# An expert block whose f16 remainders move from GpSimd to VectorE, with the weight split spread over three engines

## The chip, the cores and the metric

The kernel runs on all 8 cores of one Trainium2 chip. Each core works on one sequence of 375 frames and exchanges nothing with the others. The metric is the device time of one execution in microseconds, taken on the slowest core. TensorE (PE in the profile) multiplies; VectorE (DVE), ScalarE (ACT) and GpSimd (POOL) do the elementwise work; SyncE (SP) only issues DMAs here. Every engine works through its own list of instructions strictly in order and meets the others at semaphores.

## The reference

```
h = relu(batchnorm(conv1d(x, 5 taps) + b))
h = h + mamba(layernorm(h))        # conv of 3 taps, silu, selective scan over 371 frames with 16 states, gate, norm, projection
h = h + experts(layernorm(h)):
      probs  = softmax(x @ router_w + router_b)           # 64 experts
      top_w  = softmax(the 42 largest); comb = top_w scattered to [tokens, 64], 0 elsewhere
      hid    = gelu(einsum('td,edh->teh', x, w1) + b1)    # 64 experts x (128 -> 256)
      y      = einsum('teh,ehd->ted', hid, w2) + b2
      out    = einsum('ted,te->td', y, comb)
```

Every expert is computed for all 371 tokens of a core and weighted with `comb`.

## The kernel before

The last part, the experts, takes about half of the time (from 109 us to the end of the 260.8 us span), and the change is about it. The 64 experts are 8 groups of 8. A group has a first and a second weight matrix of 128x2048 numbers each; the code calls them parts: part 2g is w1 of group g, part 2g+1 is w2. One product in f32 accuracy is made of three in f16: weights and activations are each split into a high half and a remainder (high x high, remainder x high, high x remainder). So there are two kinds of splitting.

**Weights.** A part comes by DMA into one of 3 `stage` buffers (f32). `split_high` writes its f16 high half into the ring `w_split`, `split_low` the remainder (stage x 16 - high half). A stage buffer is free again after the remainder. The ring holds 4 groups; a new group waits until all downs of the group 4 before are done. Parts 0 to 4 are split early (high halves 0, 1, 2, 4 by ScalarE, 3 by VectorE), parts 5 to 15 by VectorE within the expert loop: after each odd step from 3 on, one of the 22 pieces (high 5, low 5, high 6, ...).

**Activations.** The loop has 64 steps n, 8 to a group. For each step:

- TensorE `up(n)`: 6 matmuls of 128x371 into a bank pair; it runs 13 steps ahead of down at first, one less with each group (`ahead_of`).
- ScalarE `gelu(n)` writes `m` (128x742, f32; 16 buffers).
- VectorE multiplies `m` with the spread routing weights (a PSUM bank of the group). This is the operation `m<-m,pair` (L994), called m(n) below. The first one of a group waits for that group's spread.
- ScalarE `high(n)` casts it to f16, `m_hi` (6 buffers); the first three are VectorE's.
- GpSimd subtracts, `m_lo = m - m_hi` (L370, 6 buffers), for all steps but 60, 62 and 63, which VectorE does at the very end.
- TensorE `down(n)`: 4 matmuls with `m_hi`, then a wait for `m_lo(n)`, then 2 matmuls with it (L559), all into one accumulating bank.

TensorE's list is written out in order: before down(n) come the ups up to n + `ahead_of(n)`; at the second step of groups 1 to 6 (n = 9, 17, 25, ...) it also issues the spread of the next group, between the up and the down:

```python
if j == 1 and 1 <= grp < GROUPS - 1:
    spread(grp + 1)
down(n)
```

ScalarE's high(n) stands right after gelu(n + max(ahead_of(n) - 3, 2)), so after gelu(n + 10) in group 0.

Ahead of the experts lies the state scan: 16 states, for each a multiply (L881) and a scan (L900) on VectorE, two exponentials on ScalarE (L669), a weighting of the result with C by GpSimd (L353), whose C rows SyncE fetches by a DMA each (L311).

Of the kernel before, what the change touches and what calls it, by code (L numbers as in the profile page):

```python
# [22 lines left out]
P = 128  # L23
# [68 lines left out]
W_RING = 4  # L92
# [7 lines left out]
DVE_LOWS = [STEPS - 4, STEPS - 2, STEPS - 1]  # L100
COMB_AT = 8
EARLY_PARTS = 5
# [3 lines left out]
def build(nc, x, tok_w, cols_in, mats_in, conv_rows, dt_row, rb_in, sel_in, w1, w2, out):  # L106
    with ExitStack() as kept:
# [17 lines left out]
        in_hi, in_lo = (sb(n, [P, MIX_TAPS, INNER], F16) for n in ("in_hi", "in_lo"))  # L125
        z_T = sb("z_T", [P, INNER])
        dt_cols = sb("dt_cols", [P, HALVES])
        diag_d = sb("diag_d", [P, HALVES, P])
        out_g, out_c, out_cc = (sb(n, [P, HALVES, DIM]) for n in ("out_g", "out_c", "out_cc"))
        out_sum, out_mean = sb("out_sum", [P, HALVES]), sb("out_mean", [P, HALVES])  # L130
        out_bias = sb("out_bias", [P, 1])
        a_capped, a_exp, a_neg = (sb(n, [P, HALVES * STATES]) for n in ("a_capped", "a_exp", "a_neg"))
# [7 lines left out]
        y0, y_cen, h1, h1_bias = (sb(n, [P, T]) for n in ("y0", "y_cen", "h1", "h1_bias"))  # L140
# [41 lines left out]
        with ExitStack() as scope:
# [39 lines left out]
            "w_hi_made w_lo_made up_done gelu_made spread_done m_made m_hi_first m_hi_made m_lo_made m_lo_last down_done o_made").split()}  # L222
# [845 lines left out]
```

## Time and profile before

| | |
|---|---|
| median of 3 runs (lowest to highest) | 260.6 us (260.2 to 261.28) |
| profiled execution, its own time | 262.87 us |
| its span (slowest core, 7) | 260.8 us; the cores lie between 255.2 and 260.8 |
| PE busy | 235.7 us (90%) |
| DVE busy | 220.1 us (84%) |
| ACT busy | 164.7 us (63%) |
| POOL busy | 156.7 us (60%), of which m_lo 61 x 2136 ns = 128.1 us |
| granted TensorE clock, tenths by slice | 9988868886888888888888888889999999999999 |

PE is busy nearly throughout, but at a granted clock of 0.81 of full speed until about 175 us. POOL is idle in the first half and full in the second. The mean share says little: the four engines are limits of different stages. The rows further down follow the expert loop, where the change is.

### The profile page before, as it was taken

The page shows a single profiled execution, that of the slowest core. Times are in us where ns is not written, and L with a number is a line of the kernel's source. Part 1 is how long each engine was busy: PE and PEld are TensorE (multiplying, and loading weights), DVE is VectorE, ACT ScalarE, POOL GpSimd, SP SyncE. Part 2 cuts the span into 40 slices and gives each one's busy share as a digit, 9 for nine tenths or more (in the row PEclk, how much of TensorE's full clock was granted, in tenths as well). Part 3 has the DMA queues.
Part 4 walks back from the last instruction along what each step waited for, and adds up shares of the span by engine and source line. Part 5 has one row for each costly group of instructions (what it writes and reads, how often), then busy time and mean ns, then how long its engine had stood idle before and what let it go on. Part 6 is the DMA issues. An engine that isn't in the chain of part 4 may idle for free.

```text
span 260.8 us, 3306 instructions; the slowest of 8 cores (255.2 to 260.8 us)
## 1 busy us (share of the span) xinstructions
PE 235.7 (90%) x1135; PEld 126.8 (49%) x1135; DVE 220.1 (84%) x261; ACT 164.7 (63%) x282; POOL 156.7 (60%) x101
## 2 busy tenths in 40 slices
PE   7999689888988989999999999997976968899994
PEld 2555325334443445555555555553543534466662
DVE  2666939999999977595999999999999999994554
ACT  4504555973454903497877685857857667698980
POOL 1000000236766510100799999999999999999971
PEclk9988868886888888888888888889999999999999
DMA  6998730052324271300012431441342200000000
GB/s 161 264 249 317 211 114 0 4 120 58 87 65 82 66 314 40 123 1 0 3 46 114 161 111 54 161 158 25 141 161 74 90 1 0 0 3 0 0 3 29
DMA packets 6946, 23.55 MB, mean 90 GB/s; under 512 B 1026, under 2 KB 4370, under 8 KB 4882
## 3 DMA queue, kind: packets, MB, share of 16 engines
q1 hardware_dynamic: 6930, 23.35, 29.1%
q8 instruction: 9, 0.15, 0.2%
q14 instruction: 7, 0.06, 0.1%
HBM read 23.13 MB, written 0.21 MB: 90 GB/s over the span
## 4 chain that ended last, share of the span: by engine, by line
PE 33%; issue 30%; DVE 16%; POOL 7%; DMA 6%; ACT 4%; SPq 3%; DVEq 0%
DVE hs L900 8%; POOL m_lo L370 7%; DMA stage<-w_dram 6%; PE pair L536 4%; PE pair L530 4%; PE pair L529 4%; DVE pair L881 4%; PE ysum L559 4%; PE ysum L555 4%; PE ysum L556 4%; PE pair L425 1%; SPq L288 1%; PE ysum L475 1%; DVE w_split L258 1%; ACT w_split L249 1%
## 5 line engine op out<-in xcount | busy, mean ns | idle before, releaser
L370 POOL TENSOR_TENSOR m_lo<-m,m_hi 128x742 f16<-128x742 f32 x61 | 128.1, 2136 | 19.9 <-DVE m_hi L997 17.5
L705 ACT ACTIVATE m<-pair,cols 128x371 f32<-128x371 f32 x126 | 65.1, 573 | 9.3 <-PE pair L536 8.2
L994 DVE TENSOR_TENSOR m<-m,pair 128x742 f32<-128x742 f32 x64 | 56.5, 918 | 12.7 <-ACT m L705 10.0
L711 ACT CAST m_hi<-m 128x742 f16<-128x742 f32 x61 | 49.1, 814 | 24.7 <-DVE m L994 24.7
L258 DVE SCALAR_TENSOR_TENSOR w_split<-stage,w_split 128x2048 f16<-128x2048 f32 x16 | 49.3, 3084 | 2.3 <-ACT w_split L249 2.2
L529 PE MATMUL pair<-x_hi,w_split 128*128 128x371 f16 x126 | 43.0, 343 | 1.9 <-ACT m L705 1.9
L530 PE MATMUL pair<-x_hi,w_split 128*128 128x371 f16 x126 | 43.0, 343 | 0.0
L556 PE MATMUL ysum<-m_hi,w_split 128*128 128x371 f16 x128 | 42.9, 336 | 0.0
L555 PE MATMUL ysum<-m_hi,w_split 128*128 128x371 f16 x128 | 42.8, 337 | 0.0
L559 PE MATMUL ysum<-m_lo,w_split 128*128 128x371 f16 x128 | 32.5, 337 | 7.7 <-POOL m_lo L370 7.4
L536 PE MATMUL pair<-x_lo,w_split 128*128 128x371 f16 x126 | 32.6, 343 | 0.0
L353 POOL TENSOR_TENSOR hc<-hs,cs 128x742 f32<-128x742 f32 x13 | 21.2, 1630 | 13.5 <-DVE hs L900 13.5
L475 PE MATMUL ysum<-hc,mats 128*128 128x371 f32 x64 | 28.2, 578 | 0.9 <-DVE hc L887 0.9
L252 DVE TENSOR_SCALAR w_split<-stage 128x2048 f16<-128x2048 f32 x12 | 28.2, 2348 | 0.0
L669 ACT ACTIVATE dA<-delta,a_neg 128x370 f32<-128x370 f32 x32 | 17.3, 597 | 15.9 <-DVE hs L900 15.6
L900 DVE TENSOR_TENSOR_SCAN hs<-dA,pair 128x742 f32<-128x742 f32 x16 | 27.0, 1690 | 0.0
L559 PEld LDWEIGHTS ysum<-m_lo,w_split 128*128 128x128 f16 x128 | 11.8, 100 | 19.6 <-POOL m_lo L370 12.6
L529 PEld LDWEIGHTS pair<-x_hi,w_split 128*128 128x128 f16 x126 | 13.0, 103 | 12.5 <-ACT m L705 3.1
L475 PEld LDWEIGHTS ysum<-hc,mats 128*128 128x128 f32 x64 | 13.9, 229 | 9.9 <-issue 5.1
L536 PEld LDWEIGHTS pair<-x_lo,w_split 128*128 128x128 f16 x126 | 12.9, 103 | 9.2 <-DVE x_lo L935 0.5
L556 PEld LDWEIGHTS ysum<-m_hi,w_split 128*128 128x128 f16 x128 | 13.0, 102 | 8.7
L555 PEld LDWEIGHTS ysum<-m_hi,w_split 128*128 128x128 f16 x128 | 13.0, 102 | 8.6
(202 smaller groups left out, 257.6 us busy)
## 6 DMA issues: line engine op xcount, KB each, us to landing
stage<-w_dram SPq DMA_DIRECT2D x16, 1024.0 KB, 6.0
cs<-c_rows SPq DMA_DIRECT2D x16, 185.5 KB, 3.4
x_all<-x_dram SPq DMA_DIRECT2D x8, 187.5 KB, 5.9
mats<-mats_dram SPq DMA_DIRECT2D x1, 688.0 KB, 8.5
tap_rows<-conv_rows_dram SPq DMA_DIRECT2D x1, 384.0 KB
tw<-tok_w_dram SPq DMA_DIRECT2D x1, 320.0 KB, 2.8
sel<-sel_dram SPq DMA_DIRECT2D x1, 256.0 KB, 10.8
out_dram<-sq SPq DMA_DIRECT2D x1, 185.5 KB, 2.3
```

The costliest lines, as they stand in the source:

```text
L258: dve.scalar_tensor_tensor(out=w_split[grp % W_RING][:, 1, layer, :], in0=stage[p % STAGES][:], scalar=WSCALE, in1=w_split[grp % W_RING][: ...
L370: pool.tensor_tensor(m_lo[n % SPLIT_BUFS][:], m[n % BUFS][:], m_hi[n % SPLIT_BUFS][:], ALU.subtract).then_inc(signal["m_lo_made"], 1)
L529: pe.matmul(into, weights(0, 0, grp, k), x_hi[:], start=True, stop=False)
L530: pe.matmul(into, weights(1, 0, grp, k), x_hi[:], start=False, stop=False)
L536: pe.matmul(into, weights(0, 0, grp, k), x_lo[:], start=False, stop=True).then_inc(signal["up_done"], 1)
L555: pe.matmul(sum_bank[:, 0:T], weights(0, 1, grp, 2 * j + h), m_hi[n % SPLIT_BUFS][:, h, :], start=False, stop=False)
L556: pe.matmul(sum_bank[:, 0:T], weights(1, 1, grp, 2 * j + h), m_hi[n % SPLIT_BUFS][:, h, :], start=False, stop=False)
L559: last = pe.matmul(sum_bank[:, 0:T], weights(0, 1, grp, 2 * j + h), m_lo[n % SPLIT_BUFS][:, h, :], start=False, stop=(n == STEPS - 1 and h ...
L705: act.activation(m[n % BUFS][:, h, :], up_banks(n)[h][:, 0:T], ACT.Gelu, scale=-1 / (XSCALE * WSCALE), bias=col["b1"][:, k:k + 1]).then_in ...
L711: act.copy(m_hi[n % SPLIT_BUFS][:], m[n % BUFS][:]).then_inc(signal["m_hi_made"], 1)
L900: dve.tensor_tensor_scan(hs[n % SCANS][:].rearrange("p h t -> p (h t)"), dA[n % DECAYS][:].rearrange("p h t -> p (h t)"), bx[n % CASTS], 0 ...
L994: dve.tensor_tensor(m[n % BUFS][:], m[n % BUFS][:], halves_of(spread_bank[1 - grp % 2][:, 0:T]), ALU.mult).then_inc(signal["m_made"], 1)
```

## The change

1. The ring `w_split` has 5 groups instead of 4. To make room, tiles of the first phases (`in_hi`, `h1` and others) share memory with the loop's buffers, and the softplus tiles `pos`, `e_abs`, `chain`, `quad` lie on `hs` and `hc`.
2. Parts 0 to 6 are loaded early (0 to 4 before), part 7 within the scan's C loads, ahead of that of state 13.
3. ScalarE makes the high halves of 0, 1, 2, 4, 5, 6, 7. For parts 4 and 5 it first scales the stage buffer in place and then casts it (two operations of 128x2048 each), before its exponentials of states 4 and 8; that of part 6 comes before state 11, that of part 7 after the scan.
4. GpSimd makes the remainders of parts 4 and 5 within the scan, in 16 pieces of 128x256, one or two behind the weighting of states 3 to 14.
5. VectorE makes the remainder of part 6 where it made that of part 4 (between the scan and the experts). Within the loop it has part 7's remainder after step 6, and the high half and the remainder of parts 8 to 15 after the steps of a table: 17 pieces instead of 22.
6. VectorE makes 23 of the activation remainders m_lo instead of 3 (`DVE_LOWS`), and no longer at the end but within the loop: that of step n after m(`low_turn(n)`).

```diff
-W_RING = 4
+W_RING = 5
-DVE_LOWS = [STEPS - 4, STEPS - 2, STEPS - 1]
+DVE_LOWS = [3, 5, 9, 11, 14, 18, 21, 23, 27, 30, 34, 36, 39, 43, 47, 50, 52, 54, 56, 58, 60, 62, 63]
-EARLY_PARTS = 5
+HIGHS = {"act": [0, 1, 2, 4, 5, 6, 7], "dve": [3, *range(8, 16)]}
+LOWS = {"dve": [0, 1, 2, 3, *range(6, 16)], "pool": [4, 5]}
+PIECES_AT = {3: 1, 4: 1, 5: 2, 6: 1, 7: 2, 8: 1, 9: 1, 10: 2, 11: 2, 12: 1, 13: 1, 14: 1}
+LOOP_SPLITS = {6: ("low", 7), **{at: (what, p) for p, first, second in (
+    (8, 9, 12), (9, 15, 18), (10, 20, 23), (11, 26, 29), (12, 31, 34), (13, 37, 40), (14, 42, 45), (15, 48, 51))
+    for at, what in ((first, "high"), (second, "low"))}}
...
+        def scaled_high(act, p):
+
+            staged(act, p)
+            act.activation(stage[p % STAGES][:], stage[p % STAGES][:], ACT.Copy, scale=WSCALE).then_inc(signal["scaled_made"], 1)
+            act.wait_ge(signal["scaled_made"], SCALED_PARTS.index(p) + 1)
+            act.copy(hi_part(p), stage[p % STAGES][:]).then_inc(signal["w_hi_act"], 1)
+
+        def scaled_low(pool, p, piece):
+            width = GROUP_COLS // LOW_PIECES
+            at = slice(width * piece, width * (piece + 1))
+            if piece == 0:
+                hi_ready(pool, p)
+            last = pool.tensor_tensor(lo_part(p)[:, at], stage[p % STAGES][:, at], hi_part(p)[:, at], ALU.subtract)
+            if piece == LOW_PIECES - 1:
+                last.then_inc(signal["w_lo_pool"], 1)
...
+        def highs_behind(n):
+
+            return max(ahead_of(n) - 3, 2)
+
+        def low_turn(n):
+
+            return min(n + highs_behind(n) + 1, PAIRS * (-(-n // PAIRS) + 1) - 1)
...
-            ahead = min(EARLY_PARTS, PARTS)
-            for p in range(ahead):
+            for p in range(7):
                 load(p)
...
             for n in range(STATES):
+                if n == 13:
+                    load(7)
...
             for n in range(STATES):
+                if n in (4, 8):
+                    scaled_high(act, SCALED_PARTS[n // 8])
+                if n == 11:
+                    split_high(act, 6)
...
-                elif n % 2 == 1:
-                    for split, p in todo[:1]:
-                        split(dve, p)
-                    todo = todo[1:]
-            for n in DVE_LOWS:
-                high_ready(dve, n)
-                dve.wait_ge(signal["down_done"], n - SPLIT_BUFS + 1)
-                dve.tensor_tensor(m_lo[n % SPLIT_BUFS][:], m[n % BUFS][:], m_hi[n % SPLIT_BUFS][:], ALU.subtract
-                                  ).then_inc(signal["m_lo_last"], 1)
+                if n in LOOP_SPLITS:
+                    what, p = LOOP_SPLITS[n]
+                    (split_high if what == "high" else split_low)(dve, p)
+                while lows and n == low_turn(lows[0]):
+                    low_split(lows.pop(0))
+            for n in lows:
+                low_split(n)
```

The first place is VectorE's list at the start of the expert loop, from m(3) on. `m<-m,pair` is m(n), `w_split<-stage` a high half of weights, `w_split<-stage,w_split` a remainder of weights, `m_lo<-m,m_hi` a remainder of activations. Before:

```order
L994 TENSOR_TENSOR m<-m,pair 128x742 [waits gelu_made]
L252 TENSOR_SCALAR w_split<-stage 128x2048 [waits stage_in2]
L994 TENSOR_TENSOR m<-m,pair 128x742 [waits gelu_made] x2
L258 SCALAR_TENSOR_TENSOR w_split<-stage,w_split 128x2048 [waits w_hi_made]
L994 TENSOR_TENSOR m<-m,pair 128x742 [waits gelu_made] x2
L252 TENSOR_SCALAR w_split<-stage 128x2048 [waits stage_in0]
L994 TENSOR_TENSOR m<-m,pair 128x742 [waits spread_done,gelu_made]
L994 TENSOR_TENSOR m<-m,pair 128x742 [waits gelu_made]
L258 SCALAR_TENSOR_TENSOR w_split<-stage,w_split 128x2048 [waits w_hi_made]
```

Now, in the changed kernel, the same place, from m(3) to the first remainder of activations, that of step 3:

```order
L1058 TENSOR_TENSOR m<-m,pair 128x742 [waits gelu_made] x4
L284 SCALAR_TENSOR_TENSOR w_split<-stage,w_split 128x2048 [waits w_hi_act]
L1058 TENSOR_TENSOR m<-m,pair 128x742 [waits gelu_made]
L1058 TENSOR_TENSOR m<-m,pair 128x742 [waits spread_done,gelu_made]
L1058 TENSOR_TENSOR m<-m,pair 128x742 [waits gelu_made]
L280 TENSOR_SCALAR w_split<-stage 128x2048 [waits stage_in2]
L1058 TENSOR_TENSOR m<-m,pair 128x742 [waits gelu_made] x3
L284 SCALAR_TENSOR_TENSOR w_split<-stage,w_split 128x2048 [waits w_hi_dve]
L1058 TENSOR_TENSOR m<-m,pair 128x742 [waits gelu_made] x2
L1049 TENSOR_TENSOR m_lo<-m,m_hi 128x742 [waits m_hi_made]
```

The remainder of step 3 was the fourth of GpSimd's list; it now stands on VectorE's list behind m(14), with three pieces of weights (7 low, 8 high, 8 low) between m(3) and it.

The second place is VectorE's list from m(16) on, the first step of group 2, which waits for that group's spread. The changed kernel only:

```order
L1058 TENSOR_TENSOR m<-m,pair 128x742 [waits spread_done,gelu_made]
L1058 TENSOR_TENSOR m<-m,pair 128x742 [waits gelu_made] x2
L284 SCALAR_TENSOR_TENSOR w_split<-stage,w_split 128x2048 [waits w_hi_dve]
L1058 TENSOR_TENSOR m<-m,pair 128x742 [waits gelu_made]
L1049 TENSOR_TENSOR m_lo<-m,m_hi 128x742 [waits down_done,m_hi_made]
```

The last row is the remainder of step 9. It stands behind m(16) to m(19) and a remainder of weights.

The third place is TensorE's list at step 9. Before:

```order
L536 MATMUL pair<-x_lo,w_split 128x371 x2
L546 MATMUL pair<-comb,sel 128x371 [waits m_made]
L555 MATMUL ysum<-m_hi,w_split 128x371 [waits m_hi_made]
L556 MATMUL ysum<-m_hi,w_split 128x371
L555 MATMUL ysum<-m_hi,w_split 128x371
L556 MATMUL ysum<-m_hi,w_split 128x371
L559 MATMUL ysum<-m_lo,w_split 128x371 [waits m_lo_made]
```

And now:

```order
L597 MATMUL pair<-x_lo,w_split 128x371 x2
L601 MATMUL pair<-comb,sel 128x371 [waits m_made]
L610 MATMUL ysum<-m_hi,w_split 128x371 [waits m_hi_made]
L611 MATMUL ysum<-m_hi,w_split 128x371
L610 MATMUL ysum<-m_hi,w_split 128x371
L611 MATMUL ysum<-m_hi,w_split 128x371
L614 MATMUL ysum<-m_lo,w_split 128x371 [waits m_lo_last]
```

TensorE's order is as it was; the spread of group 2 (`pair<-comb,sel`) stands 5 matmuls ahead of the wait for m_lo(9), and that wait is now for VectorE (`m_lo_last`) and no longer for GpSimd (`m_lo_made`).

## Rows read from the trace of the kernel before

**Rows 1.** stretch us; busy us (count) of PE, PEld, DVE, ACT, POOL; PEclk, DMA share, GB/s

```profile
121.00:147.00 26.00, 26.00 (x139) 14.54 (x137) 25.01 (x20) 20.11 (x36) 21.76 (x11) 0.81 0.18 65
147.00:175.00 28.00, 27.93 (x147) 15.72 (x146) 28.00 (x19) 19.77 (x34) 28.00 (x13) 0.81 0.33 116
175.00:221.00 46.00, 37.62 (x227) 21.06 (x226) 46.00 (x31) 31.22 (x55) 46.00 (x21) 1.00 0.21 77
```

**Rows 2.** who waited for whom from 175 us on: us in total, times, longest

```profile
PEld ysum L559 <- POOL m_lo L370: 11.9, 12, 1.7
...
PE ysum L559 <- POOL m_lo L370: 7.4, 6, 1.3
```

**Rows 3.** single TensorE matmuls in order of time: start us, duration, line, tiles

```profile
121.41 0.56 PE L546 MATMUL pair<-comb,sel 128*128 128x371 f16 x2
...
122.17 0.37 PE L529 MATMUL pair<-x_hi,w_split 128*128 128x371 f16 x1
...
135.54 0.36 PE L559 MATMUL ysum<-m_lo,w_split 128*128 128x371 f16 x1
...
147.38 0.36 PE L546 MATMUL pair<-comb,sel 128*128 128x371 f16 x1
...
148.33 0.36 PE L559 MATMUL ysum<-m_lo,w_split 128*128 128x371 f16 x1
...
175.41 0.32 PE L529 MATMUL pair<-x_hi,w_split 128*128 128x371 f16 x1
175.56 0.32 PE L530 MATMUL pair<-x_hi,w_split 128*128 128x371 f16 x1
...
221.03 0.32 PE L559 MATMUL ysum<-m_lo,w_split 128*128 128x371 f16 x1
...
256.88 0.48 PE L559 MATMUL ysum<-m_lo,w_split 128*128 128x371 f16 x2
```

**Rows 4.** VectorE at the start of the expert loop, the same columns

```profile
121.89 0.93 DVE L994 TENSOR_TENSOR m<-m,pair 128x742 f32<-128x742 f32 x1 [2.73 <-PE pair L546]
...
127.49 0.92 DVE L994 TENSOR_TENSOR m<-m,pair 128x742 f32<-128x742 f32 x1
...
130.24 1.75 DVE L994 TENSOR_TENSOR m<-m,pair 128x742 f32<-128x742 f32 x2
131.92 2.28 DVE L258 SCALAR_TENSOR_TENSOR w_split<-stage,w_split 128x2048 f16<-128x2048 f32 x1
```

**Rows 5.** VectorE's two weight-split operations while GpSimd is idle

```profile
42.48 1.22 DVE L252 TENSOR_SCALAR w_split<-stage 128x2048 f16<-128x2048 f32 x1
43.73 2.29 DVE L258 SCALAR_TENSOR_TENSOR w_split<-stage,w_split 128x2048 f16<-128x2048 f32 x1
```

**Rows 6.** VectorE's SBUF-only operations beside GpSimd; the one at 252.54 without it

```profile
149.15 3.56 DVE L258 SCALAR_TENSOR_TENSOR w_split<-stage,w_split 128x2048 f16<-128x2048 f32 x1
...
252.54 0.93 DVE L1005 TENSOR_TENSOR m_lo<-m,m_hi 128x742 f16<-128x742 f32 x1
...
253.81 1.90 DVE L1005 TENSOR_TENSOR m_lo<-m,m_hi 128x742 f16<-128x742 f32 x1 [0.35 <-ACT m_hi L711]
```

**Rows 7.** GpSimd's m_lo, all 61: duration ns min/median/max, first and last start

```profile
L370 POOL TENSOR_TENSOR m_lo<-m,m_hi x61: 1581/1605/3649, 123.5 to 253.1; 128x742 f16<-128x742 f32 x61
```

**Rows 8.** the scan: one exponential pair, one weighting, one ScalarE weight cast

```profile
64.88 1.10 ACT L669 ACTIVATE dA<-delta,a_neg 128x370 f32<-128x370 f32 x2 [1.33 <-DVE hs L900]
...
86.77 1.63 POOL L353 TENSOR_TENSOR hc<-hs,cs 128x742 f32<-128x742 f32 x1 [0.79 <-DVE hs L900]
...
L249 ACT ACTIVATE w_split<-stage x4: 1912/1912/1912, 21.8 to 88.8; 128x2048 f16<-128x2048 f32 x4
```

**Rows 9.** DMA: the C rows' store, and the loads of weights (KB each, us to landing)

```profile
50.20 0.33 SPq L307 DMA_DIRECT2D c_rows<-c_sb  x1
...
stage<-w_dram SPq DMA_DIRECT2D x16, 1024.0 KB, 6.0
```

**Rows 10.** a stretch of the scan at half clock (columns as in rows 1, TensorE only)

```profile
60.00:63.00 3.00, 2.96 (x6) 0.51 0.44 63
```

More of the change, by code:

```diff
@@ L242, in build, with hi_part, lo_part, hi_ready @@
         PARTS = 2 * GROUPS
+        def hi_part(p):
+            return w_split[p // 2 % W_RING][:, 0, p % 2, :]
+        def lo_part(p):
+            return w_split[p // 2 % W_RING][:, 1, p % 2, :]
+        def hi_ready(eng, p):
+            by = next(e for e in HIGHS if p in HIGHS[e])
+            eng.wait_ge(signal["w_hi_" + by], HIGHS[by].index(p) + 1)
+        def lo_ready(eng, p):
+            by = next(e for e in LOWS if p in LOWS[e])
+            eng.wait_ge(signal["w_lo_" + by], LOWS[by].index(p) + 1)
@@ L345, in _ @@
             pool.tensor_tensor(dx[:, 0, :], delta[:, 0, :], xc[:, 0, :], ALU.mult).then_inc(signal["dx0_made"], 1)
+            pieces = iter([(p, i) for p in LOWS["pool"] for i in range(LOW_PIECES)])
             for n in range(STATES - 1):
@@ L357, in _ @@
                                        ).then_inc(signal["weighed"], 1)
+                for _ in range(PIECES_AT.get(n, 0)):
+                    scaled_low(pool, *next(pieces))
             pool.wait_ge(signal["addend_made"], 1)
@@ L675, in _ @@
             act.preload_act_table_set("natural_log_exp_and_others")
-            for p in range(4, EARLY_PARTS):
-                split_high(act, p)
+            split_high(act, 7)
             for h in range(HALVES):
@@ L700, in gelu @@
             def gelu(n):
-                after(act, signal["m_lo_made"], n - BUFS + 1)
+                if n >= BUFS:
+                    low_ready(act, n - BUFS)
                 for h in range(2):
@@ L720, in _ @@
                 gelu(n)
-                while split < STEPS and split + max(ahead_of(split) - 3, 2) <= n:
+                while split < STEPS and split + highs_behind(split) <= n:
                     high(split)
@@ L985, in _, with low_split @@
             dve.tensor_tensor(cw[:, :, 1, :], cw[:, :, 0, :], cw_hi[:], ALU.subtract).then_inc(signal["cw_lo_made"], 1)
-            todo = [(split, p) for p in range(EARLY_PARTS, PARTS) for split in (split_high, split_low)]
+            def low_split(n):
+                high_ready(dve, n)
+                after(dve, signal["down_done"], n - SPLIT_BUFS + 1)
+                dve.tensor_tensor(m_lo[n % SPLIT_BUFS][:], m[n % BUFS][:], m_hi[n % SPLIT_BUFS][:], ALU.subtract
+                                  ).then_inc(signal["m_lo_last"], 1)
+            lows = list(DVE_LOWS)
             for n in range(STEPS):
```

109 lines of the change are left out of this document (56 added, 53 removed).

## The prediction

> **What bounds the kernel now.** I read four views in this order. First the stretches of the expert loop [rows 1]: until 175 us TensorE is busy all the time at a granted clock of 0.81; after it the clock is 1.00, TensorE is busy 37.6 of 46 us, and VectorE and GpSimd are both full. Then the waits [rows 2]: after 175 us TensorE's weight loads and matmuls for m_lo wait for GpSimd, 11.9 and 7.4 us. Third, single matmuls [rows 3]: one stands 0.19 us behind the other at 0.81 (five from 147.38 to 148.33) and 0.158 us at 1.00 (175.41 to 175.56; 12 of them 1.89), so a step of 12 costs 2.29 and 1.89 us. Last, the two engines that are full. GpSimd's m_lo takes 1.6 us, but up to 3.65 [rows 7], and VectorE's weight operations take 2.28 and 1.22 us when GpSimd is idle [rows 5] and 3.56 beside it [rows 6]; its m(n) stand 0.84 us apart everywhere (two from 130.24 to 131.92 [rows 4]) with one operand in PSUM. So operations that work on SBUF alone exclude each other between these two engines. The loop is TensorE's until 175 us and this pair's afterwards.
>
> **The change, part by part.** All times are core 7's of the profiled execution: span 260.8 us, own time 262.87, median of the runs 260.6. I work out how much later or earlier the end comes and apply it to the median.
>
> *The gain on offer.* From 122.17 us TensorE has 720 matmuls left (55 ups and 64 downs of 6, 6 spreads). With no wait: 52.8 us to 175 at 0.19 are 276; the other 444 at 0.158 take 70.2 us, so the last would come at 245 instead of 256.9 [rows 3]. Relief of GpSimd is worth 11.7 us at most. Its load does fall: 20 fewer m_lo x 1.6 = 32 us, and five fewer weight pieces (7 high and low early, 5 and 6) on VectorE in the loop.
>
> *What the new places cost: step 3.* VectorE comes to m_lo(3) after m(3) to m(14), a remainder, a high half and a remainder of weights. m(3) starts at 127.49 [rows 4]. 12 x 0.84 + 2.2 + 1.25 + 2.2 (starts of neighbours in [rows 5] are 1.25 apart, a remainder 2.2) = 15.7, and 0.85 for m_lo itself (0.93 by [rows 6], overlapping its neighbours): 144.1 us. I charge nothing for GpSimd here, since it runs out of work: its next m_lo wait for ScalarE's casts. TensorE needs m_lo(3) at 135.54 [rows 3]. It cannot pass that wait. **Stall 8.6 us.**
>
> *Step 9.* From there to the spread of group 2 TensorE has 11.84 us of its own work (135.54 to 147.38): 155.9. m(16) waits for that spread and starts 0.5 us after it (121.41 to 121.89 [rows 3, 4]): 156.4, and VectorE, done with its list up to there at 148.0, stands idle for 8 us. Behind it come m(16), m(17), m(18), a remainder of weights, m(19), m_lo(9): 4 x 0.84 + 2.2 + 0.85 = 6.4 us, 162.8 instead of 148.33. TensorE has only four matmuls between the spread and its wait. This one holds however early VectorE is. Down(9) is 14.5 us late.
>
> *The price of meeting GpSimd.* A VectorE operation on SBUF alone may wait for one of GpSimd's in progress: nothing at best [rows 5], at worst 3.56 - 2.28 = 1.3 us [rows 6]; 1.90 - 0.93 = 1.0 for an m_lo. GpSimd has 41 x 1.6 = 66 us of work in a loop of some 146, of which VectorE's exclusive operations (9 remainders, 8 high halves, 23 m_lo) take 50; it is active in two thirds of what is left, and half an operation remains on average: 0.5 us each. But behind a spread on which TensorE then stalls, TensorE's ups stand still too, so no gelu, no cast and no m_lo reach GpSimd: there I take 0. Ends kept for all: 0 and 1.3.
>
> The Trainium skill bears on this. Its page "SBUF — State Buffer", section "Who interferes with whom", says a VectorE instruction with two SBUF inputs and a GpSimd one that reads SBUF hold a common port as a lock, the second waiting for the whole of the first; by this moving m_lo to VectorE shortens a holding of the port (1.6 to 0.85), but does not take it away. If they only shared bandwidth, no operation would wait for a whole one, and the sum would be the one with 0. The trace agrees with the lock: 3.56 [rows 6].
>
> *The rest of the loop*, the same way, with 0.5 at each SBUF-only operation but behind a spread:
> - m_lo(11): m, high half, m, m_lo are 3.8 + 1.0 after 162.8, 167.6; m_lo(14) 173.3, while TensorE's own work lasts until 174.5. From here the clock is 1.00.
> - Down 15 and 16, the spread of group 3 at 178.5, m(24) at 179.0. m_lo(18) stands behind m(24) to m(27) and a high half: 3.4 + 1.25 + 0.85 = 5.5 us, 184.5; TensorE was there at 181.2. Stall 3.3.
> - m_lo(21) 191.1 (6.6 us after the last; stall 0.9), m_lo(23) 195.0. Spread of group 4 at 197.2, m(32) 197.7; m_lo(27) behind four m and a remainder: 6.4, 204.1; TensorE 201.8. Stall 2.3.
> - m_lo(30) 209.7, in time; spread of group 5 at 213.9, m(40) 214.4; m_lo(34), (36), (39) at 216.9, 221.7, 228.3: stalls 0.3, 1.0, 0.9.
> - down(41) at 231.3 against 221.03 before: 10.3 later.
>
> From down(41) on TensorE was nearly gapless before (221.03 to 256.88, 35.85 us for about 225 matmuls), and it is now: VectorE has one operation per two steps beside the m. So the end comes **10.3 us later**. With 0 everywhere the same walk gives down(41) at 228.2, 7.2 later; with 1.3 everywhere some 29 later, which would need GpSimd busy throughout, and it has 66 us of work in 146. I take the value near the lower end for that reason.
>
> *The scan: nothing.* 16 pieces of GpSimd, a third of a weighting of 1.63 us [rows 8] each, 0.6 us, make 9.6 us; its idle time is 0.79 per state, 9.5 over the 12 states. It falls behind by less than 1 us; its result is wanted by the scan three states later, some 4 us. ScalarE's five casts of 1.91 us lie in idle 1.33 us per state [rows 8]; four buffers of exponentials stand ahead. If both covers fail, the price is under 1 us. At its end VectorE's own weightings may meet a piece: up to 0.6 us. The loads of parts 5 and 6 are issued at 42 to 46 us, when their stages come free; the last takes 6.0 us and so may hold up the C rows' store at 50.20 [rows 9] by up to 2 us. GpSimd's first weighting waits for the scan, and there are about 2 us of cover. I take 0, and keep 0 to 1.
>
> *The ring of five* frees nothing that was waited for: no wait for downs stood before a weight operation in the trace. Nothing.
>
> **Prediction: 260.6 + 10.3 = 270.9 us.**
>
> **The rivals.**
> - *GpSimd's relief wins.* If the m_lo of VectorE came in time, the loop would be TensorE's own: 245 at best, with only the stall at step 3 paid (8.6 us at 0.81 are 7.1 at the end) 252, so 249 to 256 us. For it: both engines of the pair are full after 175 us [rows 1] and lose load. Against it: the sum for step 9 holds no contention and no queue, only the order. It decides if VectorE reaches m(14) before 135.5. The two stalls of steps 3 and 9 alone (14.5 x 0.158/0.19 = 12.1) use up the 11.7.
> - *Break-even.* Those two and no more: about 261. Against it: step 18 costs at least 4 x 0.84 + 1.25 + 0.85 = 5.5 us behind a spread that TensorE leaves with 2.7 us of work.
> - *Half clock.* After TensorE has idled in the scan, 3 us run at 0.51 [rows 10]. If each of the four long stalls (3, 9, 18, 27) is followed by such 3 us, two cost 1.1 and two 1.5: 5.2 more, 276.1. Against it: part of it lies under VectorE's chain. The Trainium skill, "TensorE: Matmul & The Clock Gate", section "What's actually happening", has the clock fall to half after idling and return when busy; the trace agrees at 60 us (0.51).
> - *Full clock sooner.* If the stalls bring the clock to 1.00 before 175 us, some 3 to 4 us of TensorE's part between steps 3 and 14 go: 267.4. For it: the whole loop is less dense. Against it: nothing here shows what lifts it.
>
> **How the numbers follow.** The stalls as worked out, 0.68 (267.8, with no contention anywhere, to some 277, with 1.0 where I took 0.5); half clock 0.13; full clock sooner 0.07; relief wins 0.07; break-even 0.05, part of it slower. A measurement here tells about 0.5% from no change. Faster 0.07, same 0.04, slower 0.89. The range, 265 to 279, takes in both clock cases and leaves out relief and break-even.
>
> **What would show it.** Two long waits "PE L614 <- DVE m_lo" of 8 to 9 and 5 to 7 us, near 136 and 157 us, and VectorE idle before m(16) with the spread as releaser. GpSimd idle within the loop. down(41) near 231. Wrong if down(3) continues before 140, or if m(16) doesn't wait. The scan's end should stay within 1 us of 94.

## The result, and the profile after

| | before | after |
|---|---|---|
| median (lowest to highest), us | 260.94 (260.2 to 263.42), 4 runs | 282.1 (281.13 to 282.21), 4 runs |
| ratio after to before, 95% interval | | 1.0798 (1.0764 to 1.0833) |
| profiled execution, own time | 262.87 | 282.12 |
| its span, core 7 | 260.8 | 280.3 |
| PE, DVE, ACT, POOL busy | 235.7, 220.1, 164.7, 156.7 | 223.8, 221.0, 172.7, 115.0 |

The kernel is 8% slower. I forecast slower, by 10.3 us; it is 21.2 to 21.5 us (282.1 against 260.94 and 260.6), outside my range of 265 to 279. In some executions the cores of a die show a lower granted clock and take some per cent longer; the ratios below leave these out, and none is given where too few others are left.

GpSimd is busy 42 us less, as intended, and VectorE's total stayed the same; but the engine that bounds the kernel, TensorE, is busy 12 us less in a span that is 20 us longer.

The stretches of the expert loop in the changed kernel, core 7 (stretch us; busy us and count of PE, PEld, DVE, ACT, POOL; granted clock, DMA share, GB/s). The first three are those of [rows 1]:

```profile
121.00:147.00 26.00, 14.89 (x79) 7.98 (x77) 23.96 (x23) 12.76 (x24) 10.46 (x6) 0.75 0.25 81
147.00:175.00 28.00, 21.51 (x115) 12.07 (x114) 16.85 (x14) 15.35 (x28) 10.44 (x7) 0.81 0.15 51
175.00:221.00 46.00, 38.49 (x217) 22.14 (x216) 33.09 (x28) 29.39 (x52) 25.54 (x14) 0.90 0.17 61
221.00:240.00 19.00, 15.33 (x87) 8.68 (x85) 15.63 (x13) 11.54 (x21) 9.74 (x5) 0.91 0.01 1
240.00:278.00 38.00, 35.76 (x223) 21.28 (x221) 34.47 (x29) 28.85 (x50) 20.35 (x12) 1.00 0.00 1
...
142.00:146.00 4.00, 3.73 (x13) 1.83 (x14) 3.02 (x4) 1.28 (x3) 0.00 (x0) 0.50 0.63 229
```

Before, TensorE had 139 matmuls in the first stretch and 147 in the second; now it has 79 and 115. Until 175 us it was the bound and did not wait; now it idles 11.1 and 6.5 us of these two stretches. From 240 us on nothing is lost against the kernel before. The last row shows the four microseconds behind the first stall: clock 0.50.

Who waits for whom, changed kernel, core 7, from 100 us on (us in total, times, longest):

```profile
POOL m_lo L431 <- ACT m_hi L769: 62.7, 24, 12.6
ACT m L763 <- PE pair L597: 50.9, 32, 12.5
PEld ysum L614 <- DVE m_lo L1049: 33.8, 10, 11.4
PE ysum L614 <- DVE m_lo L1049: 29.8, 7, 11.1
DVE m L1058 <- PE pair L601: 24.9, 5, 10.1
```

These rows close a circle. TensorE waits 29.8 us for remainders of VectorE, VectorE 24.9 us for the spreads of TensorE, ScalarE 50.9 us for TensorE's ups and GpSimd 62.7 us for ScalarE's casts. In the kernel before, from 100 us on, the same links were short (GpSimd waited 2.4 us for casts), and TensorE's wait was for GpSimd:

```profile
ACT m L705 <- PE pair L536: 8.2, 14, 1.1
PE ysum L559 <- POOL m_lo L370: 7.4, 6, 1.3
...
DVE m L994 <- PE pair L546: 2.7, 1, 2.7
```

The downs of TensorE that waited, in order of time (start us, duration; idle time before in brackets). They answer the rows at 135.54 and 148.33 in [rows 3]:

```profile
142.27 0.80 PE L614 MATMUL ysum<-m_lo,w_split 128*128 128x371 f16 x2 [11.07 <-DVE m_lo L1049]
...
154.69 0.32 PE L601 MATMUL pair<-comb,sel 128*128 128x371 f16 x1
...
162.07 0.80 PE L614 MATMUL ysum<-m_lo,w_split 128*128 128x371 f16 x2 [6.43 <-DVE m_lo L1049]
...
185.78 0.49 PE L614 MATMUL ysum<-m_lo,w_split 128*128 128x371 f16 x1 [3.19 <-DVE m_lo L1049]
...
208.10 0.33 PE L614 MATMUL ysum<-m_lo,w_split 128*128 128x371 f16 x1 [3.21 <-DVE m_lo L1049]
...
225.98 0.67 PE L614 MATMUL ysum<-m_lo,w_split 128*128 128x371 f16 x2 [3.55 <-DVE m_lo L1049]
...
240.44 0.32 PE L614 MATMUL ysum<-m_lo,w_split 128*128 128x371 f16 x1
...
276.56 0.32 PE L614 MATMUL ysum<-m_lo,w_split 128*128 128x371 f16 x1
```

The stalls are at down(3), (9), (18), (27) and (34); the row at 154.69 is the spread of group 2. The last two rows are down(41) and down(63): 240.44 and 276.56, against 221.03 and 256.88.

VectorE in the changed kernel, the chains of steps 3, 9 and 34:

```profile
119.40 0.93 DVE L1058 TENSOR_TENSOR m<-m,pair 128x742 f32<-128x742 f32 x1 [2.27 <-ACT m L763]
...
139.62 1.75 DVE L1058 TENSOR_TENSOR m<-m,pair 128x742 f32<-128x742 f32 x2
141.29 0.92 DVE L1049 TENSOR_TENSOR m_lo<-m,m_hi 128x742 f16<-128x742 f32 x1
...
155.12 2.60 DVE L1058 TENSOR_TENSOR m<-m,pair 128x742 f32<-128x742 f32 x3 [10.10 <-PE pair L601]
157.64 2.70 DVE L284 SCALAR_TENSOR_TENSOR w_split<-stage,w_split 128x2048 f16<-128x2048 f32 x1
...
220.85 2.29 DVE L284 SCALAR_TENSOR_TENSOR w_split<-stage,w_split 128x2048 f16<-128x2048 f32 x1
223.06 0.92 DVE L1058 TENSOR_TENSOR m<-m,pair 128x742 f32<-128x742 f32 x1
223.89 2.03 DVE L1049 TENSOR_TENSOR m_lo<-m,m_hi 128x742 f16<-128x742 f32 x1
```

m_lo(3) begins 21.9 us after m(0) (141.29 - 119.40), behind m(14). m(16) waits 10.10 us for the spread at 154.69. The row at 220.85 is the remainder of weight part 13 behind m(40); it stands ahead of m_lo(34), and in my walk it does not exist.

All 23 of VectorE's activation remainders (duration ns, lowest/median/highest), beside [rows 7]:

```profile
L1049 DVE TENSOR_TENSOR m_lo<-m,m_hi x23: 915/1497/2329, 141.3 to 275.3; 128x742 f16<-128x742 f32 x23
```

The median is 1.50 us where the operation alone takes 0.92. Of the 23, 14 start while a GpSimd m_lo is in progress, and each of these ends 0.78 to 0.79 us after that one ends, for example:

```profile
190.36 2.06 DVE L1049 TENSOR_TENSOR m_lo<-m,m_hi 128x742 f16<-128x742 f32 x1
...
190.04 1.60 POOL L431 TENSOR_TENSOR m_lo<-m,m_hi 128x742 f16<-128x742 f32 x1 [7.07 <-ACT m_hi L769]
```

The other nine take 0.92 us. The Trainium skill's "SBUF — State Buffer", "Who interferes with whom", calls the shared port an exclusive lock; the trace agrees, since the end follows GpSimd's end and not the length of the overlap. The lengthening goes up to 1.41 us.

### The profile page after: what moved, and what is told of

The parts are those of the page before. It is cut to its first block, busy times and chain, and to the rows that moved or that the text cites. A ratio compares the mean times of both kernels' runs of the same rounds, so it can differ in the third digit from the quotient of the medians.

```text
span 280.3 us, 3320 instructions; the slowest of 8 cores (276.8 to 280.3 us)
## 1 busy us (share of the span) xinstructions
PE 223.8 (80%) x1135; PEld 122.6 (44%) x1135; DVE 221.0 (79%) x276; ACT 172.7 (62%) x287; POOL 115.0 (41%) x97
## 4 chain that ended last, share of the span: by engine, by line
DVE 32%; PE 30%; DMA 13%; ACT 9%; POOL 7%; issue 5%; SPq 3%; DVEq 0%; POOLq 0%; ACTq 0%
DVE m L1058 11%; DVE w_split L284 8%; DMA cs<-c_rows 6%; PE ysum L614 6%; DVE m_lo L1049 6%; DMA stage<-w_dram 5%; POOL hc L412 5%; PE ysum L610 4%; PE ysum L611 4%; PE pair L590 4%; PE pair L591 3%; PE pair L597 3%; ACT m L763 3%; DVE w_split L280 2%; POOL w_split L299 1%
## 5 line engine op out<-in xcount | busy, mean ns | idle before, releaser
L431 POOL TENSOR_TENSOR m_lo<-m,m_hi 128x742 f16<-128x742 f32 x41 | 76.5, 1876 | 93.0 <-ACT m_hi L769 62.7
L763 ACT ACTIVATE m<-pair,cols 128x371 f32<-128x371 f32 x126 | 64.8, 575 | 55.9 <-PE pair L597 50.9
L1058 DVE TENSOR_TENSOR m<-m,pair 128x742 f32<-128x742 f32 x64 | 57.1, 918 | 33.8 <-PE pair L601 24.9
L614 PE MATMUL ysum<-m_lo,w_split 128*128 128x371 f16 x128 | 33.3, 344 | 30.0 <-DVE m_lo L1049 29.8
L610 PE MATMUL ysum<-m_hi,w_split 128*128 128x371 f16 x128 | 42.9, 338 | 0.0
L1049 DVE TENSOR_TENSOR m_lo<-m,m_hi 128x742 f16<-128x742 f32 x23 | 35.7, 1555 | 0.2 <-ACT m_hi L769 0.2
L284 DVE SCALAR_TENSOR_TENSOR w_split<-stage,w_split 128x2048 f16<-128x2048 f32 x14 | 34.1, 2436 | 1.7 <-ACT w_split L278 1.7
L536 PE MATMUL ysum<-hc,mats 128*128 128x371 f32 x64 | 24.3, 504 | 2.1 <-POOL hc L412 1.0
L412 POOL TENSOR_TENSOR hc<-hs,cs 128x742 f32<-128x742 f32 x13 | 21.2, 1631 | 6.7 <-DMA cs<-c_rows 5.0
L508 PE MATMUL pair<-bc,pick 128*128 128x371 bf16 x32 | 8.1, 344 | 11.5 <-DVE hs L958 9.3
L610 PEld LDWEIGHTS ysum<-m_hi,w_split 128*128 128x128 f16 x128 | 13.1, 103 | 8.8 <-issue 1.7
L611 PEld LDWEIGHTS ysum<-m_hi,w_split 128*128 128x128 f16 x128 | 13.1, 103 | 8.7 <-issue 1.4
```

What stands on the lines that cost most here:

```text
L284: dve.scalar_tensor_tensor(out=lo_part(p), in0=stage[p % STAGES][:], scalar=WSCALE, in1=hi_part(p), op0=ALU.mult, op1=ALU.subtract).then_i ...
L431: pool.tensor_tensor(m_lo[n % SPLIT_BUFS][:], m[n % BUFS][:], m_hi[n % SPLIT_BUFS][:], ALU.subtract).then_inc(signal["m_lo_made"], 1)
L610: pe.matmul(sum_bank[:, 0:T], weights(0, 1, grp, 2 * j + h), m_hi[n % SPLIT_BUFS][:, h, :], start=False, stop=False)
L611: pe.matmul(sum_bank[:, 0:T], weights(1, 1, grp, 2 * j + h), m_hi[n % SPLIT_BUFS][:, h, :], start=False, stop=False)
L614: last = pe.matmul(sum_bank[:, 0:T], weights(0, 1, grp, 2 * j + h), m_lo[n % SPLIT_BUFS][:, h, :], start=False, stop=(n == STEPS - 1 and h ...
L763: act.activation(m[n % BUFS][:, h, :], up_banks(n)[h][:, 0:T], ACT.Gelu, scale=-1 / (XSCALE * WSCALE), bias=col["b1"][:, k:k + 1]).then_in ...
```

## The experiments

Step n means the time from down(n-1) to down(n); a step of 12 matmuls takes 1.90 us at clock 1.00 and 2.29 at 0.81. Single times are core 7's of the profiled execution. The experiments ran on several chips, beside executions of the kernel before with medians of 262.7 to 267.9 us, so each ratio is to the kernel before on the same chip.

### 1. Everything but the 20 remainders (a_lows_back)

```diff
-DVE_LOWS = [3, 5, 9, 11, 14, ..., 60, 62, 63]
+DVE_LOWS = [STEPS - 4, STEPS - 2, STEPS - 1]
```

> The whole change but the 20 moved activation remainders: VectorE again has only those of steps 60, 62, 63, at the end. Theory (TensorE waits for remainders that stand late on VectorE's list): no stall at steps 3, 9, 18, 27, 34, and the pair VectorE/GpSimd has 5 weight pieces less than before, so 253 to 258 us. Rival (the ring, the early splits or the scan's pieces cost the time): 262 us or more, with the scan's end later than 94 us. Rival (VectorE and GpSimd are simply overloaded in the loop): 258 to 262.

Measured 256.46 us (255.97 to 257.76), ratio 0.9745 (0.9673 to 0.9817), as the theory had it. Its core 7:

```profile
175.00:221.00 46.00, 43.13 (x268) 25.58 (x267) 37.21 (x28) 36.74 (x65) 46.00 (x23) 1.00 0.12 45
...
PE ysum L614 <- POOL m_lo L431: 3.4, 5, 1.2
```

In the stretch from 175 to 221 us TensorE is busy 43.1 us instead of 37.6, while VectorE, which was full there, is busy 8.8 us less (37.2 instead of 46.0). The ring, the early splits and the pieces within the scan together are a gain of some 2.5% (1.8 to 3.3); the remainders, moved to these places, cost that gain and 8% besides.

### 2. The kernel before with only the 20 remainders (b_only_lows)

```diff
-DVE_LOWS = [STEPS - 4, STEPS - 2, STEPS - 1]
+DVE_LOWS = [3, 5, 9, 11, 14, ..., 60, 62, 63]    # placed by low_turn, as in the change
```

On a step that has both, the remainder stands ahead of the piece of weights, so that the ring of four can't wait in a circle.

> The kernel before with nothing but the 20 activation remainders moved to VectorE, at the same turns as in the change; where a weight piece falls on the same step the remainder goes first, since with a ring of four groups they would wait for each other otherwise. Theory (late on the list): m(14) came at 152.6 us before, so down(3) waits from 135 to 153 and the time is 285 to 300 us. Rival (GpSimd's relief is worth something and the rest of the change costs the time): 250 to 262 us.

Measured 300.97 us (299.2 to 302.52). Too few executions count for a ratio, so the time is an upper bound. down(3) came at 147.34, and there is a wait that neither the kernel before nor the changed one has:

```profile
PE ysum L568 <- DVE m_lo L1001: 29.5, 7, 13.6
DVE w_split L252 <- PE ysum L568: 24.4, 4, 10.1
```

The stalls are there without the rest of the change, so they belong to the remainders. And the ring of five, which I had costed at nothing, seems to do something once the downs are late: with four groups VectorE's weight pieces wait 24.4 us for downs.

### 3. The spread four steps earlier (c_spread_early)

```diff
-                if j == 1 and 1 <= grp < GROUPS - 1:
-                    spread(grp + 1)
+                if j == 5 and grp < GROUPS - 2:
+                    spread(grp + 2)
```

> The changed kernel, with TensorE's spread of a group issued four steps earlier (at steps 5, 13, 21, ... instead of 9, 17, 25, ...), so that VectorE is not held at m(16), m(24), ... Theory (the stalls at 9, 18, 27 and 34 come from the spread standing right ahead of a wait whose remainder stands behind it): the stall at step 3 stays at 11 us, those four fall from 27 us together to under 6, their half-clock stretches go; 262 to 270 us. Rival (VectorE's load and its meetings with GpSimd set the loop): 277 us or more.

Measured 265.64 us (261.92 to 275.5), ratio 1.0058 (1.0009 to 1.0108). The wait at step 3 stays, since no spread stands ahead of it. It is 8.33 us and not the 11 that I expected, as the granted clock was 0.81 here and TensorE came to it later:

```profile
144.24 0.80 PE L614 MATMUL ysum<-m_lo,w_split 128*128 128x371 f16 x2 [8.33 <-DVE m_lo L1049]
```

Steps 9, 18, 27 and 34 take 2.29, 1.90, 2.21 and 2.44 us instead of 8.65, 5.35, 5.27 and 5.61. So the four later stalls were the circle: TensorE issues the spread, VectorE starts the group behind it, and TensorE has four matmuls until it needs the first remainder of that chain. Two moved lines take back 7 of the 8%.

### 4. No half clock behind the stalls (d_warm, h_warm_short)

```diff
+                if n in WARM_AT:                       # ahead of down(n)'s first matmul
+                    keep_warm(pe, ysum[0][:, 0:512], WARM_AT[n])   # idle matmuls, no result used
# d_warm:       WARM_AT = {3: 50, 9: 28, 18: 14, 27: 13, 34: 14}
# h_warm_short: WARM_AT = {3: 30, 9: 18, 18: 10, 27: 9, 34: 10}
```

> The changed kernel, with idle matmuls of 128x512 on TensorE ahead of the five long waits (50 at step 3, 28 at 9, 14, 13 and 14 at 18, 27 and 34), into a bank that nothing reads, about as long as the stalls. Theory (each stall is followed by a stretch at half clock, which costs steps 4, 5, 10, 11, 19, 28, 29, 35 together some 10 us, of which part lies beside VectorE's chain): those steps take 1.9 us, the granted clock stays at 1.00 or 0.81, time 275 to 279 us. Rival (these steps wait for other engines, not for the clock): 281 to 284 us.

d_warm took 282.18 us (281.01 to 285.09), ratio 1.0761 (1.0643 to 1.0879). That is the time of the rival, but the time alone does not decide, because the idle matmuls at steps 3 and 9 lasted longer than the stalls (15.42 and 9.83 us instead of 13.13 and 8.65). No step behind a stall was slow any more: step 4 2.29, step 10 2.29, steps 19, 28 and 35 1.91. The second run has fewer idle matmuls.

> The changed kernel with idle matmuls ahead of the five long waits as in the run before with them, but fewer (30, 18, 10, 9 and 10), so that they end before the remainder comes. Theory (half clock behind a stall costs 5 us or so of the end): the waits are no longer than in the changed kernel, the steps behind them take 1.9 or 2.3 us, and the time is 275 to 279 us. Rival (the clock costs nothing, VectorE's chain hides it): 281 to 283 us.

h_warm_short took 277.25 us (274.69 to 286.01). Behind the wait at step 9, its TensorE and its granted clock from 162.5 us:

```profile
162.26 0.49 PE L617 MATMUL ysum<-m_lo,w_split 128*128 128x371 f16 x2 [2.56 <-DVE m_lo L1052]
162.59 0.32 PE L591 MATMUL pair<-x_hi,w_split 128*128 128x371 f16 x1
...
162.50:164.50 2.00, 2.00 (x15) 1.21 (x14) 2.00 (x3) 0.59 (x2) 0.00 (x0) 1.00 0.99 414
```

down(9) comes as late as without them (162.26 and 162.07), but the matmuls behind it stand 0.16 us apart instead of 0.31. Steps 10, 19, 28 and 35 take 1.91 us instead of 3.70, 3.27, 2.78 and 3.56, and down(63) comes at 268.69 instead of 276.56. Only at step 3 were they too few: 4.60 us of idling were left (11.07 without them), and step 4 took 3.70 us as before:

```profile
142.82 0.80 PE L617 MATMUL ysum<-m_lo,w_split 128*128 128x371 f16 x2 [4.60 <-DVE m_lo L1052]
```

The half clock was part of the outcome.

### 5. Steps 3 and 5 back on GpSimd (e_first_back)

```diff
-DVE_LOWS = [3, 5, 9, 11, 14, ..., 60, 62, 63]
+DVE_LOWS = [9, 11, 14, ..., 60, 62, 63]
```

> The changed kernel with the activation remainders of steps 3 and 5 back on GpSimd, 21 left on VectorE; the spreads stand where they stood. Theory: the stall at step 3 goes (11 us, and 2.6 us of half clock behind it), so m(16) is held by the spread only from about 145 us and down(9) waits 7 us as before; 266 to 271 us. Rival (VectorE's load sets the pace, a stall removed at one step comes back at the next): 276 us or more.

Measured 273.49 us (269.92 to 275.13), between what the theory and the rival had (up to 271, from 276). Step 3 takes 2.29 us, step 9 8.89 and step 10 3.69:

```profile
152.57 0.80 PE L614 MATMUL ysum<-m_lo,w_split 128*128 128x371 f16 x2 [6.23 <-DVE m_lo L1049]
```

The stall at 9 comes without the one at 3. My sum for step 9 had said so: it holds however early VectorE is.

### 6. Part 13's weight remainder one step earlier (g_piece13)

```diff
-    ... (13, 37, 40), ...
+    ... (13, 37, 39), ...
```

> The changed kernel with one weight piece of VectorE moved by one step: the remainder of part 13 after m(39), where VectorE then waits for a spread anyway, instead of after m(40), ahead of the activation remainder of step 34. Theory (that piece is what made the wait at step 34 5.6 us long): down(34) waits 1 to 2 us instead of 3.7, its half-clock stretch goes, and the time falls by 3 to 5 us, 277 to 279 us. Rival (the lost time comes back at the next remainders, 36 and 39): 281 to 283 us.

Measured 277.8 us (276.85 to 279.58). Now only m(40) and m(41) stand between the spread of group 5 and m_lo(34):

```profile
217.25 1.77 DVE L1058 TENSOR_TENSOR m<-m,pair 128x742 f32<-128x742 f32 x2 [2.61 <-PE pair L601]
218.93 0.93 DVE L1049 TENSOR_TENSOR m_lo<-m,m_hi 128x742 f16<-128x742 f32 x1
```

Steps 34 and 35 take 2.30 and 1.91 us instead of 5.61 and 3.56, and no other step grew by over 0.4. One number in a table was worth 5.0 us on these two steps and 4.3 in the medians (282.1 and 277.8, not measured side by side).

### 7. The remainders from step 14 on, with the early spread (j_from_14)

```diff
-DVE_LOWS = [3, 5, 9, 11, 14, ..., 60, 62, 63]
+DVE_LOWS = [14, 18, 21, ..., 60, 62, 63]           # and the spread of experiment 3
```

> The changed kernel with both placements mended: spreads issued four steps earlier, and the activation remainders of steps 3, 5, 9, 11 back on GpSimd (19 left on VectorE, from step 14 on). Theory: no stall over 3 us anywhere, no half clock, the loop runs at TensorE's own pace (2.29 us a step until 173 us, 1.90 after it), 249 to 253 us, below the 256.5 of the kernel with the remainders at the end. Rival (contention of VectorE and GpSimd eats the relief): 255 to 258 us.

Measured 267.32 us (256.8 to 269.56), but 256.8 and 256.84 in the two executions that count. By that time it fits the rival; the trace shows a stall again. Up to step 13 no step is over 3.3 us, but step 14 takes 8. VectorE ahead of it, and TensorE's down(14):

```profile
152.75 2.59 DVE L1058 TENSOR_TENSOR m<-m,pair 128x742 f32<-128x742 f32 x3
155.26 2.72 DVE L284 SCALAR_TENSOR_TENSOR w_split<-stage,w_split 128x2048 f16<-128x2048 f32 x1
157.91 2.31 DVE L1049 TENSOR_TENSOR m_lo<-m,m_hi 128x742 f16<-128x742 f32 x1
...
160.27 0.80 PE L614 MATMUL ysum<-m_lo,w_split 128*128 128x371 f16 x2 [5.90 <-DVE m_lo L1049]
```

The rows follow each other without a gap: VectorE is behind, and the first remainder in its list pays for that. It also met GpSimd (2.31 us instead of 0.92).

### 8. The remainders from step 30 on, and the spread alone (l_from_30, k_a_spread, a_again)

```diff
# l_from_30: the changed kernel with
+DVE_LOWS = [30, 34, 36, 39, 43, ..., 60, 62, 63]   # and the spread of experiment 3, (13, 37, 39)
# k_a_spread: experiment 1 with the spread of experiment 3
# a_again: experiment 1
```

> The changed kernel with the spread issued four steps earlier, the remainders of steps 3 to 27 back on GpSimd (VectorE keeps 30, 34, 36, 39, 43 and so on), and part 13's weight remainder behind m(39). Theory of the backlog (VectorE starts the loop some nine steps behind ScalarE and works it off at about half a step per step): by step 30 it has caught up, so m_lo(30) is in time, no step is above 3 us, and the run ends with or below the kernel that has only the ring and the early splits: 250 to 256 us, ratio to the kernel before 0.96 to 0.98. Rival (the first remainder on VectorE stalls wherever it stands, because its turn is set by the ahead distance and not by a backlog): step 30 takes 5 to 8 us with a half-clock step behind it, total 259 to 263 us.

> The ring of five, the early splits and the scan pieces of the change, the 20 remainders on GpSimd as before, and the spread issued four steps earlier. Theory: with GpSimd's remainders TensorE never stalled on VectorE's chain behind a spread, so the earlier spread only takes away VectorE's uncritical idle time (17.5 us of waits for a spread): within 1 us of the same kernel without it, 254 to 257 us, ratio 0.97 to 0.98. Rival (the spread's wait did delay m(n) and through it the gelus and GpSimd's remainders): 3 to 5 us less, 251 to 253 us.

> The kernel with only the ring of five, the early splits and the scan pieces once more, on the same chip as the two others of this call, so that they can be set against it: 256 us again, ratio to the kernel before 0.967 to 0.982.

| | executions in the ratio, us | ratio to before, 95% interval |
|---|---|---|
| l_from_30 | 251.93 to 254.83 | 0.9450 (0.9401 to 0.9499) |
| k_a_spread | 254.05 to 255.41 | 0.9528 (0.9489 to 0.9568) |
| a_again | 254.45 to 256.22 | 0.9550 (0.9504 to 0.9596) |

The kernel before took 266.77 us here, so these ratios flatter all three; the kernel of a_again had 0.9745 on the chip of experiment 1. Among themselves l_from_30 is ahead of a_again by 1%, with intervals that barely part and single times that overlap; of k_a_spread, which has the early spread too, even the intervals overlap. So VectorE's remainders from step 30 on cost nothing here, and that they gain is not shown. Core 7 of l_from_30, from 120 us on:

```profile
DVE m L1058 <- ACT m L763: 6.3, 5, 2.2
PEld ysum L614 <- DVE m_lo L1049: 3.6, 5, 1.4
...
PE ysum L614 <- DVE m_lo L1049: 1.5, 3, 1.0
PE ysum L614 <- POOL m_lo L431: 1.0, 1, 1.0
```

TensorE waits 2.5 us in the whole loop, where it waited 7.4 before from 175 us on alone and 29.8 in the changed kernel. No step is over 3.3 us; the rival, a stall at the first remainder wherever it stands, falls. The theory of the backlog fits: at step 14 the remainder comes 5.9 us late, at step 30 it does not. (m_lo(30) also stands 8 steps behind its own m and m_lo(14) 9; no run parts the two.) The early spread without VectorE's remainders moves the median by 0.5 us, less than the spread of the times.

### 9. Both missed things taken away (m_both)

```diff
-    ... (13, 37, 40), ...
+    ... (13, 37, 39), ...
+WARM_AT = {3: 40, 9: 20, 18: 10, 27: 9}            # idle matmuls as in experiment 4
```

> The changed kernel with the two things that my sum had left out taken away together: part 13's weight remainder behind m(39) instead of m(40), and idle matmuls (40, 20, 10, 9) ahead of the waits at steps 3, 9, 18 and 27, so that no step behind a stall runs at half clock. Theory (what was missed are these two, and the stalls of the prediction stand otherwise): 282.1 - 4.3 - 5 to 8 = 270 to 273 us, with the last down some 10 to 12 us earlier than in the changed kernel (276.6 on core 7), and steps 3, 9, 18 and 27 still of 13, 8.7, 5.5 and 5.3 us. Rival (most of the excess is VectorE's operations taking longer beside GpSimd, and these two hide in it): 275 to 277 us.

Measured 276.9 us (275.51 to 282.51), ratio 1.0501 (1.0421 to 1.0581). By its time it fits the rival; its trace says something else. Its loop on core 7:

```profile
110.00:120.00 10.00, 9.99 (x56) 5.70 (x56) 8.37 (x46) 9.33 (x23) 0.00 (x0) 0.81 0.01 2
...
121.75 0.93 DVE L1061 TENSOR_TENSOR m<-m,pair 128x742 f32<-128x742 f32 x1 [2.74 <-PE pair L602]
...
269.92 0.48 PE L617 MATMUL ysum<-m_lo,w_split 128*128 128x371 f16 x2
```

From m(0) to down(63) it takes 148.2 us (269.92 - 121.75), 9.0 less than the changed kernel's 157.2 (276.56 - 119.40). But it begins 2.35 us later. Part of that is the clock: it is 0.81 before the loop, as in the kernel before, while the changed kernel's is 1.00:

```profile
110.00:120.00 10.00, 8.95 (x58) 5.33 (x56) 7.35 (x41) 9.65 (x20) 0.00 (x0) 1.00 0.00 1
```

From the end of the scan to m(0) this costs 1.6 us: 26.94 us at 0.81 (94.81 to 121.75) and 25.33 at 1.00 (94.06 to 119.40), and so on every core of every run here at either clock. The other 0.75 us arose before the scan's end. My theory wanted the last down 10 to 12 us earlier and 270 to 273 us; it came 6.6 us earlier, as I had left the clock out of it, again, and as the 40 idle matmuls outlasted the wait at step 3 (24.2 us from m(0) to down(3), 22.9 in the changed kernel).

## Why the prediction was right in direction and wrong in size

Interval by interval, core 7, in us (experiment 9 is the prediction's own case: no half clock, no part 13 ahead of m_lo(34), clock 0.81 at first):

| from, to | predicted | changed | experiment 9 |
|---|---|---|---|
| m(0), down(3) | 22.2 | 22.9 | 24.2 |
| down(3), spread(2) | 11.8 | 12.4 | 11.8 |
| spread(2), down(9) | 6.9 | 7.4 | 7.4 |
| down(9), spread(3) | 15.7 | 17.4 | 14.9 |
| spread(3), down(18) | 6.0 | 6.3 | 6.3 |
| down(18), spread(4) | 12.7 | 14.4 | 13.1 |
| spread(4), down(27) | 6.9 | 8.0 | 7.9 |
| down(27), spread(5) | 9.8 | 11.5 | 9.8 |
| spread(5), down(34) | 3.0 | 6.4 | 3.2 |
| down(34), down(41) | 14.4 | 14.5 | 13.4 |
| down(41), down(63) | 35.9 | 36.1 | 36.1 |
| all | 145.3 | 157.2 | 148.2 |

In experiment 9 every interval but the first is within 1.1 us of my walk; the first is 2.0 longer, 1.3 of them because 40 idle matmuls outlasted that stall. So the circle between the spread and the remainder, and its order, stood. What failed:

- **The rival "half clock" was no rival but a term.** I gave it 5.2 us and a chance of 0.13, "part of it lies under VectorE's chain". None did: behind down(3), (9), (18) and (27) the steps 4, 5, 10, 11, 19, 28 and 29 took 3.69, 2.73, 3.70, 3.05, 3.27, 2.78 and 2.69 us instead of 1.90, together 8.6. These intervals are TensorE's own, from the end of a wait to the next spread, and the spread is what VectorE waits for; nothing covers them. The rule of the Trainium skill that I had cited, half clock behind idling ("TensorE: Matmul & The Clock Gate", "What's actually happening"), applied at each of the five stalls; the trace agrees with 0.50 from 142 to 146 and from 162 to 166 us, behind the first two.
- **"down(34) at 216.9, stall 0.3"** left out the remainder of part 13 (2.29 us) between m(40) and m_lo(34), a missed row of VectorE's order. The interval from the spread to down(34) is 3.4 us longer for it: 2.2 for the operation itself, and 1.1 because m_lo(34), so late, met a GpSimd operation (2.03 us at 223.89 instead of 0.92). Step 35 behind it, at half clock, adds 1.7: 5.1 us, of which experiment 6 gives back 5.0 on these two steps and 4.4 by down(41).
- **The clock of the first half.** I carried 0.81 until 175 us over from [rows 1]. The changed kernel had 1.00 from 94 to the first stall. The loop began 2.5 us earlier: 1.6 by the clock between the scan's end and m(0), as in experiment 9, and 0.9 because the scan itself ended that much earlier (94.06 and 94.94). And from down(3) to spread(3), the stalls' half clock taken off, it is 3.3 us shorter than I had it (12.4 + 17.4 - 5.6 against 11.8 + 15.7). My rival "full clock sooner" (3 to 4 us) was right in size and came together with the main case, not instead of it. Its reason did not hold, so the size is luck: no stall brought the clock to 1.00, as it was 1.00 before the first one, and in experiment 3 it was 0.50 behind the stall (144 to 148 us) and then 0.81 again (150 to 160 us). But at step 3 it gains nothing: TensorE arrives earlier and waits 11.1 us instead of 8.6 for a VectorE that is no faster.
- **The base.** The profiled execution of before took 262.87 us, 2.3 above its median. Against the profiled times the loss is 19.3 us (282.12 - 262.87), against the medians 21.5; I applied a difference of the first kind to a median.

Added up for core 7: 10.3 predicted, + 8.6 + 5.1, - 2.5 for the earlier start, and - 1.8 for the rest of the table (those 3.3 us, less 1.5 for the differences of the other intervals): 19.7, as measured (276.56 - 256.88). The last term is what the table leaves, so it is the first four that were tested and not the closing of the sum.

What held: the stalls at 3 and 9 and VectorE's idle time ahead of m(16), 10.1 us and released by the spread; the price of the lock behind a spread, which I took as 0 and which was 0 for m_lo(3), (9) and (18), though 0.6 and 1.1 us for (27) and (34); the neutral end (35.9 and 36.1). The scan held too. From dx on GpSimd (52.47 us before, 51.17 now) to the end of VectorE's last weighting it took 42.9 us, 42.5 before:

```profile
93.50 1.43 DVE L887 TENSOR_TENSOR hc<-hs,cs 128x371 f32<-128x371 f32 x3
...
92.19 1.87 DVE L945 TENSOR_TENSOR hc<-hs,cs 128x371 f32<-128x371 f32 x3
```

GpSimd's first weighting waited for its C rows, not for the scan, which is the late load I had weighed:

```profile
57.38 3.29 POOL L412 TENSOR_TENSOR hc<-hs,cs 128x742 f32<-128x742 f32 x2 [5.00 <-DMA cs<-c_rows]
```

The prediction's "7 high and low early" is misread: only the high half of part 7 is early, and its remainder stayed in the loop, where the sum for step 3 has it.

Two things weren't settled: which of the ring, the early splits and the scan's pieces makes the 2.5% of experiment 1, and what decides whether the clock is 0.81 or 1.00 ahead of the loop (below).

## What to carry to other kernels

When work moves to an engine that also feeds the waiting engine, write down its whole list between the last thing it needs from the other and the first thing the other needs from it, every row of it; a table of positions can hide 2.3 us in one number. A stall on TensorE as long as those here (3.2 to 11.1 us) costs its length and then the steps behind it at half clock, so either put both into the sum or fill the stall with idle matmuls that end just before it does. And a remainder may move to the other engine only where that engine has caught up: from step 30 on, with the earlier spread, it cost nothing; from step 3 on, as first placed, 8% and the gain of the rest of the change.

## What the hardware showed

- Each of the five stalls, of 3.2 to 11.1 us of idle TensorE, was followed by steps at half clock. In h_warm_short the idle matmuls left 4.6 us of idling at step 3, and half clock followed; they left 2.6 us at step 9, and the clock stayed at 1.00.
- The granted clock from 100 to 118 us, a part that hardly differs between these kernels, was one of two values and the same for the two cores of a pair (0 and 1, 2 and 3, ...): 0.81 on six cores of the kernel before, on none of the changed one, on two of the shorter idle matmuls' run, on all eight in experiments 3 and 9, on none in experiment 7. It moves the loop's start by 1.6 us (26.94 us from the scan's end to m(0), or 25.3). It does not follow from the kernel alone, since experiment 1 and a_again, the same kernel on two chips, had 0.81 on six cores and on two; what decides it stays open.
- VectorE's remainder of 128x742 took 0.92 us when no GpSimd m_lo was in progress at its start (9 of 23), and otherwise ended 0.78 to 0.79 us after that one's end, so up to 2.33 us.
